# A reordered front, per-group expert gates and an interleaved square root in a graph and expert kernel on one core

**Profiler page.** The page is one execution under the profiler, slowest core; times in us unless marked ns, Lnnn a source line. Parts: engine busy times, 40 slices in busy tenths (PEclk is TensorE's granted clock), DMA queues, the critical chain, the costliest instruction groups (busy, mean ns, idle before and its releaser), DMA issues.

```text
span 2177.5 us, 27641 instructions
## 1 busy us (share of the span) xinstructions
PE 1715.0 (79%) x7584; PEld 1170.5 (54%) x7584; DVE 977.1 (45%) x2209; ACT 451.5 (21%) x994; POOL 1309.2 (60%) x1285
## 2 busy tenths in 40 slices
PE   1634798999999400999488898888945899999996
PEld 1534565777777300444233333333325788888885
DVE  8966799411111465555166666656665111111110
ACT  1544553222222100222000000000002232233321
POOL 0377787777777767777577777777730233333331
PEclk9855899999999755999755555666555899999998
DMA  7310000122221132663333333333353576677664
GB/s 183 123 38 7 3 4 15 33 61 48 65 45 44 38 131 83 211 203 137 108 105 105 105 105 106 104 106 104 105 116 111 154 199 188 192 200 193 194 195 122
DMA packets 196712, 239.01 MB, mean 110 GB/s; under 512 B 61182, under 2 KB 157123, under 8 KB 196195
## 3 DMA queue, kind: packets, MB, share of 16 engines
q1 hardware_dynamic: 127730, 146.29, 21.2%
q0 software_dynamic: 55792, 78.77, 16.2%
q10 hardware_dynamic: 13120, 13.11, 1.8%
HBM read 168.74 MB, written 68.19 MB: 109 GB/s over the span
## 4 chain that ended last, share of the span: by engine, by line
POOL 35%; PE 31%; issue 13%; DVE 11%; DMA 7%; ACT 2%; DVEq 0%; SPq 0%; POOLq 0%; ACTq 0%
POOL arena L648 14%; POOL pay L630 11%; PE psum L1196 10%; PE psum L1208 10%; POOL rec_c L609 9%; DMA arena<-tab_rel,arena 4%; PE psum L973 2%; PE psum L1157 1%; DVE arena L1563 1%; POOL arena L636 1%; PE psum L1084 1%; PE psum L1022 1%; DMA tab_val<-rows 1%; DVE got L1317 1%; PE psum L1186 1%
## 5 line engine op out<-in xcount | busy, mean ns | idle before, releaser
L1157 PE MATMUL psum<-arena,hot 128*128 128x256 f32 x832 | 449.3, 655 | 103.1 <-DMA arena<-tab_rel,arena 81.5
L609 POOL DMA_INDIRECT rec_c<-arena x392 | 421.0, 1074 | 119.5 <-issue 119.5
L648 POOL DMA_INDIRECT arena<-tab_rel,arena x416 | 393.3, 945 | 142.4 <-issue 103.6
L1157 PEld LDWEIGHTS psum<-arena,hot 128*128 128x128 f32 x832 | 196.1, 290 | 356.5 <-DMA arena<-tab_rel,arena 142.0
L630 POOL DMA_INDIRECT pay<-tab_src,src_sorted x256 | 243.3, 950 | 82.7 <-issue 77.7
L670 POOL DMA_INDIRECT acc_out<-arena,slot_ids x64 | 101.9, 1592 | 282.4 <-DVE arena L1945 184.0
L1609 DVE TENSOR_SCALAR hot<-psum,arena 128x128 f32<-128x128 f32 x416 | 170.2, 410 | 185.2 <-PE psum L1157 176.8
L1196 PE MATMUL psum<-arena 128*128 128x256 f32 x1024 | 228.0, 381 | 0.8 <-ACT arena L899 0.8
L1208 PE MATMUL psum<-arena 128*128 128x256 f32 x1024 | 226.3, 379 | 0.0
L1196 PEld LDWEIGHTS psum<-arena 128*128 128x128 f32 x1024 | 195.7, 191 | 28.0 <-ACT arena L899 1.2
L1208 PEld LDWEIGHTS psum<-arena 128*128 128x128 f32 x1024 | 192.1, 190 | 24.8
(11 more groups left out here) (391 smaller groups left out, 1813.2 us busy)
## 6 DMA issues: line engine op xcount, KB each, us to landing
arena<-in_L_ffn_W SPq DMA_DIRECT2D x64, 1024.0 KB, 5.4
tab_rel<-arena SPq DMA_DIRECT2D x104, 256.0 KB, 2.3
tab_y<-arena ACTq DMA_DIRECT2D x20, 640.0 KB, 3.4
arena<-tab_y SPq DMA_DIRECT2D x20, 640.0 KB, 9.4
arena<-tab_rel,arena POOLq DMA_INDIRECT x416, 2.8
rec_c<-arena POOLq DMA_INDIRECT x392, 2.2
arena<-in_L_ffn_W SPq DMA_DIRECT2D x8, 512.0 KB, 5.5
pay<-tab_src,src_sorted POOLq DMA_INDIRECT x256, 2.4
```

Of the source, the lines that this page charges most:

```text
L609: pool.indirect_dma_start(rec_c, bass.IndirectOffsetOnAxis(ap=pk[:, c, 3:4].bitcast(I32), axis=0), pk[:, c, :], None).then_inc(slot, 16)
L648: pool.indirect_dma_start(rel_rows[:, j % 16, :], None, tab_rel, bass.IndirectOffsetOnAxis(ap=index_rel[:, j:j + 1], axis=0)).then_inc(slo ...
L1157: pe.matmul(ps[q % 4][:, 0:D], hot[:, q % 4, :], rel_rows[:, w * 8 + q, :], start=True, stop=True).then_inc(s("rel_spread"), 1)
```

**Old kernel.**

| | us |
| --- | --- |
| median of 3 runs | 2180.5 (2180.09 to 2181.09) |
| the profiled execution, its own time | 2179.27 |
| its span | 2177.5 |
| GpSimd busy | 1309.2 (60%) |
| TensorE busy | 1715.0 (79%) |
| VectorE busy | 977.1 (45%) |
| ScalarE busy | 451.5 (21%) |

**Task.**

```python
x = x + _L0_gnn_ref(_layernorm(x, axis=-1), edge_index, L0_gnn_weight, L0_gnn_attn_l, L0_gnn_attn_r)
x = x + _L0_ffn_ref(_layernorm(x, axis=-1)[None], ...)[0]
x = x + _L1_gnn_ref(_layernorm(x, axis=-1), edge_weight, L1_gnn_weight, src, dst, edge_type_8)
x = x + _L1_ffn_ref(_layernorm(x, axis=-1)[None], ...)[0]
# _L0_ffn_ref: a graph attention over 32768 edges and the self loops scores 4 experts; all 4 are computed
a_src = (h * att_src).sum(-1)
a_dst = (h * att_dst).sum(-1)
e = jax.nn.leaky_relu(a_src[src] + a_dst[dst], negative_slope=0.2)
...
topk_s, topk_i = jax.lax.top_k(scores, TOP_K)
w = jax.nn.softmax(topk_s, axis=-1)
...
# _L1_gnn_ref
transformed = jnp.einsum('ni,rio->rno', h, weight)
msg = transformed[edge_type, edge_src] * norm[:, None]
agg = jax.ops.segment_sum(msg, edge_dst, num_segments=h.shape[0])
return jax.nn.relu(agg)
# _L1_ffn_ref: top 2 of 8 experts
gate_logits = xf @ Wg + bg
top_w, top_i = jax.lax.top_k(gate_logits, TOP_K)
```

**Modification.** In the front, VectorE takes the statistics of X ahead of the counts of edges per block, forms the attention weights while ScalarE takes the square root, and forms the counts by adding halves three times before a shorter reduction. The numbers and block one-hots of the second graph's edges are made between the last score statistics and the score copies, and the node scores after the fifth group of lane one-hots. The gates of the dense experts are made per group of tiles, from the sum gathers of that group: group 0 ahead of the relation products, group 1 after the first two norms, the others inside the loop over tiles. Fourteen scatters move from c4 to c3. The load of sorted_c moves from SyncE's queue, where it stood ahead of the last three tiles' stores, to ScalarE's, after its loop. In the last gate, ScalarE copies 14 tiles before the square root, the choice of experts is made for 20 tiles and then for the rest, the running counts take one scan in place of eight, and a token's number takes one product in place of two.

```diff
-        SCATTERS = {"a1": 12, "a2": 6, "a3": 6, "c1": 60, "c2": 64, "c3": 66, "c4": CC - 214}
+        SCATTERS = {"a1": 12, "a2": 6, "a3": 6, "c1": 60, "c2": 64, "c3": 80, "c4": CC - 228}
...
+        halves = part(B0, NB, CC // 2, dt=BF16)
+        quarters = part(B0 + NB * CC // 4, NB, CC // 4, dt=BF16)
+        eighths = part(B0, NB, CC // 4, dt=BF16)[:, :, 0:CC // 8][:, :, 0:CC // 8]
...
-                    if t == NT - 3:
-                        all_landed("c4")
-                        sp.wait_ge(s("acc_done"), E0 * NB)
-                        sp.dma_start(sorted_c, rec_c.rearrange("(p t) r -> p t r", p=P)).then_inc(s("sorted_in_c"), 16)
...
-                with act.Fori(1, NT // 2 - 1) as i:
+                with act.Fori(1, 7) as i:
+                    both(i, False, False)
+                std(k)
+                with act.Fori(7, NT // 2 - 1) as i:
...
+            def weights_self(g):
+                lo, hi = score_group(g)[0], score_group(g)[-1] + 1
+                exp_of(scale2[:, lo:hi], f"self_exp{g}")
+
+            def weights_top(g):
+                lo, hi = score_group(g)[0], score_group(g)[-1] + 1
+                act.wait_ge(s("asked"), ASKS[f"std_agg{g}"])
+                act.activation(gy[:, lo:hi], gy[:, lo:hi], ACT.Sqrt, bias=eps[:, 0:1]).then_inc(s("answered"), 1)
+                exp_of(gates[:, lo:hi, 0:E0], f"top_exp0_{g}")
...
+            weights_self(0)
+            weights_top(0)
...
+            weights_self(1)
+            weights_top(1)
             for t in range(NT):
+                g, a = t // BIG_TILES, t % BIG_TILES
                 if t + 1 < NT:
                     rel_turned(t + 1)
                 rel_kept(t)
-                if t % BIG_TILES == 2 and t // BIG_TILES + 1 < GROUPS:
-                    rel_std(t // BIG_TILES + 1)
-
-            std("gate")
+                if a == 2 and g + 1 < GROUPS:
+                    rel_std(g + 1)
+                if a == 3 and g + 2 < GROUPS:
+                    weights_self(g + 2)
+                if a == 4 and g + 2 < GROUPS:
+                    weights_top(g + 2)
+
+            for q in range(16):
+                act.wait_ge(s(f"got{q}"), END["c4"][q])
+            act.wait_ge(s("acc_done"), E0 * NB)
+            act.dma_start(sorted_c, rec_c.rearrange("(p t) r -> p t r", p=P)).then_inc(s("sorted_in_c"), 16)
...
-            bucket_counts()
...
                     val_turn(t + 1)
                 val_product(t)
+                if t == 3:
+                    bucket_counts()
...
-                if n in (0, 16, 32):
-                    pe.wait_ge(s("slot_hots"), n // 16 + 1)
-                mm = pe.matmul(ps[2][:, 0:2 * UNITS], lane_hot[:, n // 4, :, n % 4], id_parts[:, n // 4, :, n % 4],
+                if n // 4 in SLOT_PARTS and n % 4 == 0:
+                    pe.wait_ge(s("slot_hots"), SLOT_PARTS.index(n // 4) + 1)
+                mm = pe.matmul(ps[2][:, 0:UNITS], lane_hot[:, n // 4, :, n % 4], id_parts[:, n // 4, :, n % 4],
...
-                ch(red(row_cnt[:], ohv, AX.X, ALU.add))
+
+            def bucket_rows():
+                ch(tt(halves, ohv[:, :, 0:CC // 2], ohv[:, :, CC // 2:CC], ALU.add))
+                ch(tt(quarters, halves[:, :, 0:CC // 4], halves[:, :, CC // 4:CC // 2], ALU.add))
+                ch(tt(eighths, quarters[:, :, 0:CC // 8], quarters[:, :, CC // 8:CC // 4], ALU.add))
+                ch(red(row_cnt[:], eighths, AX.X, ALU.add))
...
+                for c0 in range(0, CB, 64):
+                    ch(tt(hot_blk[:, c0:c0 + 64, :], blk_b[:, c0:c0 + 64].unsqueeze(2).to_broadcast([P, 64, NB]),
+                          ps[7][:, 0:NB].unsqueeze(1).to_broadcast([P, 64, NB]), ALU.is_equal))
...
+            def node_scores():
+                dve.wait_ge(s("score_copied"), NT)
+                terms = pay[:].rearrange("p c r -> p (c r)")[:, 0:NT * SC].rearrange("p (t c) -> p t c", c=SC)
+                for o, a in ((nodes[:, :, SC:SC + SH], asrc_b), (adm5[:, :, 0:SH], adst_b)):
+                    ch(tt(terms, nodes[:, :, 0:SC], a[:].unsqueeze(1).to_broadcast([P, NT, SC]), ALU.mult))
+                    ch(red(o.rearrange("p t h -> p t h"), terms.rearrange("p t (h e) -> p t h e", e=E0), AX.X, ALU.add))
+                ch(dve.memset(adm5[:, :, SH:SH + 1], 1.0))
+                dve.sem_inc(s("nodes_ready"), 1)
...
                         dve.wait_ge(s("lane_mm"), g - 1)
                     lanes_of(g)
+                    if g == 4:
+                        node_scores()
...
                 ch(tsc(var[:], var[:], 1.0 / D, None, ALU.mult))
                 dve.scalar_tensor_tensor(out=var[:], in0=tmpn[:], scalar=0.25, in1=var[:], op0=ALU.mult, op1=ALU.add).then_inc(s("asked"), 1)
+                if k == "val":
+                    attention_weights()
...
                     ch(dve.scalar_tensor_tensor(out=shift[:], in0=mean[:], scalar=-1.0, in1=rstd[:], op0=ALU.mult, op1=ALU.mult))
                     dve.sem_inc(s("val_rstd"), 1)
+                    bucket_rows()
+                    bucket_starts()
                     for n in range(NB + 1):
...
                 if g > 0:
                     score_norms(g - 1)
                 score_stats(g)
+            edge_numbers()
             score_norms(GROUPS - 1)
-            dve.wait_ge(s("score_copied"), NT)
+            edge_blocks()
+            edge_places()
             fe = nodes[:, :, 0:SC]
-            big = term_prods
-            for o, a in ((nodes[:, :, SC:SC + SH], asrc_b), (adm5[:, :, 0:SH], adst_b)):
-                ch(tt(big, fe, a[:].unsqueeze(1).to_broadcast([P, NT, SC]), ALU.mult))
-                ch(red(o.rearrange("p t h -> p t h"), big.rearrange("p t (h e) -> p t h e", e=E0), AX.X, ALU.add))
-            ch(dve.memset(adm5[:, :, SH:SH + 1], 1.0))
-            dve.sem_inc(s("nodes_ready"), 1)
-            dve.wait_ge(s("edges_in"), 32)
-            edge_places()
...
+            def self_weights(g):
+                lo, hi = score_group(g)[0], score_group(g)[-1] + 1
+                n = hi - lo
+                for t in range(lo, min(hi, NB)):
+                    dve.wait_ge(s(f"got{t % 16}"), START["sum"][t % 16] + 16 * (t // 16 + 1))
+                seg_max, both_max, own = node_sum[:, lo:hi, EDGE:RES], gx[:, lo:hi, 0:SH], small2[:, lo:hi]
+                ch(tt(seg_max, seg_max, has[:, lo:hi].unsqueeze(2).to_broadcast([P, n, SH]), ALU.mult))
+                ch(tt(seg_max, seg_max, gy[:, lo:hi].unsqueeze(2).to_broadcast([P, n, SH]), ALU.add))
+                ch(tt(both_max, seg_max, own, ALU.max))
+                ch(tt(scale2[:, lo:hi, 0, :], seg_max, both_max, ALU.subtract))
+                ch(tt(scale2[:, lo:hi, 1, :], own, both_max, ALU.subtract))
+                dve.sem_inc(s("asked"), 1)
+                dve.wait_ge(s("answered"), ASKS[f"self_exp{g}"])
+                theirs, mine = scale2[:, lo:hi, 0, :], scale2[:, lo:hi, 1, :]
+                total, agg, den = node_sum[:, lo:hi, 0:SC], agg_b[:, lo:hi, 0:SC], agg_b[:, lo:hi, SC:EDGE]
+                ch(tt(den, node_sum[:, lo:hi, SC:EDGE], theirs, ALU.mult))
+                ch(tt(den, den, mine, ALU.add))
+                ch(tt(heads(total), heads(total), theirs.unsqueeze(3).to_broadcast([P, n, SH, E0]), ALU.mult))
+                ch(tt(heads(agg), heads(fe[:, lo:hi]), mine.unsqueeze(3).to_broadcast([P, n, SH, E0]), ALU.mult))
+                ch(tt(agg, agg, total, ALU.add))
...
+            def gate_weights(g):
+                lo, hi = score_group(g)[0], score_group(g)[-1] + 1
+                n = hi - lo
...
+                ag, den, one, feg = agg_b[:, lo:hi, 0:SC], agg_b[:, lo:hi, SC:EDGE], gy[:, lo:hi], fe[:, lo:hi]
+                ch(tsc(den, den, 1e-16, None, ALU.add))
+                ch(dve.reciprocal(small2[:, lo:hi], den))
...
+                dve.sem_inc(s("asked"), 1)
+                dve.wait_ge(s("answered"), ASKS[f"std_agg{g}"])
+                ch(dve.reciprocal(one, one))
...
+                ch(tt(gt, gt, one.unsqueeze(2).to_broadcast([P, n, E0]), ALU.mult))
...
+            self_weights(0)
+            gate_weights(0)
             for a in range(3):
                 mix_step(0, a)
             rel_norm(0)
             rel_norm(1)
+            self_weights(1)
+            gate_weights(1)
             for t in range(NT):
                 if t + 2 < NT:
                     rel_norm(t + 2)
                 rel_kept(t)
-                if t // BIG_TILES + 1 < GROUPS:
-                    mix_step(t // BIG_TILES + 1, t % BIG_TILES)
+                g, a = t // BIG_TILES, t % BIG_TILES
+                if g + 1 < GROUPS:
+                    mix_step(g + 1, a)
+                if a == 3 and g + 2 < GROUPS:
+                    self_weights(g + 2)
+                if a == 4 and g + 2 < GROUPS:
+                    gate_weights(g + 2)
...
+            def choose(lo, hi):
...
+                def pick_first(values, best, c):
+                    top = at_top[:, lo:hi, :]
```

(97 more changed lines are left out.)

118 lines of the change are left out of this document (36 added, 82 removed).

**Predicted.** The prediction took VectorE's own work to bound the front, with GpSimd's stream and TensorE's products both ending near 1045. Its sum was 2180.5 - 25 (relation gathers) - 18 (last gate) = 2137.5 us; predicted 2138, range 2124 to 2156.

**Outcome.** Change in run time: -1.5%.

The kernel takes 2147.2 us after the change (median of 4 runs, 2145.09 to 2148.57), beside 2180.8 us before on the same chip (2180.09 to 2182.01): a ratio of 0.9845, 95% interval 0.9827 to 0.9862. It is 33.6 us faster. The forecast was 42.5 us faster, 2138 us; the time lies within the range. The profiled execution after took 2145.09 us, the fastest of its four, with a span of 2142.9 us beside 2177.5 before.

A forecast was written before the change was run, and what follows sets the result against it.

The forecast's parts named there:

- The front: From the start until the sources are known: VectorE's own work counts; 15 us off that time.
- The 3 us that the cheaper count was to give: VectorE's work ahead of its first mix at 103.62: the cheaper count of edges gives some 3 us.
- the values gathered earlier once the norms come first: GpSimd's value gathers in the front: earlier with the norms first; no size given.
- The middle: GpSimd's wait of 10.36 us for the sums: 14 scatters fill it, last scatter 15 + 10 = 25 us earlier.
- the front's term: The 15 us off the time at which the sources are known, counted in the last scatter's 25 us.
- The gate work among the products: TensorE's relation products: per-group gates start them some 35 us earlier, later groups' gates halt them about 25 us in all.
- The feared other side: Gates halt relation products 14 us per group, ScalarE exchanges double that: relation gathers 30 us later, about 2190 us; slower 0.03.
- The relation gathers: Their start, after last scatter and relation products both end near 1045: about 25 us earlier, at 1060.
- the hand-over: From last scatter to relation gathers: stores no longer behind the load of sorted_c, which ended GpSimd's wait of 15.98 us.
- The last gate: Waits for ScalarE's square root and last copy go, choosing twice costs 3 us, scan and number products give 4: 18 us.
- the stages that were to keep their lengths: Source gathers, dense experts, the 416 relation gathers and the 32 expert blocks: lengths unchanged.

**Why the prediction was right in direction and too large by 9 us.**

**What made the kernel faster.** Two causes bring nearly all of the 34.6 us between the spans. First, GpSimd's stream of 723 small transfers (25 gathers of values, 392 scatters, 25 segment starts, 256 source and 25 sum gathers), which sets the end up to the relation gathers, lost its inner waits. It waited 4.97 us ahead of the source gathers and 10.36 us ahead of the sum gathers; both waits are 0.30 us of issue now, and the last scatter comes 14.7 us earlier. The hand-over from the last scatter to the relation gathers fell by a further 4.4 us: 19.1 us in all. With the 14 scatters alone put back where they were, the kernel took 2153.58 us; with the load of the sorted edges alone back in SyncE's queue, 2152.67 us. Second, the last gate fell by 16.4 us, 10.7 of it because ScalarE's square root runs among the gate tiles and not ahead of the copies. With that square root alone put ahead of the copies, the kernel took 2159.16 us, VectorE waited 11.03 us for the copies again and the gate took 75.34 us instead of 64.61.

**The front: the wrong step.** The prediction took VectorE to bound the front and took 15 us off the time at which the sources are known. VectorE had them 11.7 us earlier (365.68, before 377.35). The 3 us that the cheaper count was to give ahead of the first mix did not come: the mix started at 103.50, before 103.62, since VectorE, with the statistics first, idled 4.73 us for X. And the transfers that need the sources started only 5.1 us earlier (373.01, before 378.11; in four other kernels with this front 2.4 to 3.9 us earlier), because GpSimd was still scattering. GpSimd's wait there had been 4.97 us, and no more than about that could be had: as long as GpSimd's own transfers up to there stay the same, a gain of VectorE ahead of a wait of 4.97 us is worth 4.97 us. That wait stood in the trace of before, and the prediction did not use it. With the front alone put back, VectorE lost 11.1 us at the segment ends and the relation gathers started only 6.0 us later, of which up to 2 us are the spread between two traces; the kernel took 2151.20 us.

**What would have made the front worth more.** The prediction had the values gathered earlier once the norms come first. They were gathered 2.35 us later. SyncE issued its first store of values at 46.20 us, behind 14 parameter loads that took its queue 13.90 us, while TensorE had its first value product at 36.18; TensorE then idled 11.23 us, and its first products after that took 1.97 us in place of 1.06, at half the clock, which is about what the 2.35 us are. With the 14 loads put behind the stores the first value gather started at 75.53 in place of 88.06 and the kernel took 2142.61 us, 5 us below the change as it is. Whether the order of the queue or the DMA engines, which the loads kept busy, did most of that was not separated. The Trainium skill, "DMA: Bandwidth & Descriptors", section "Issuing engines are not separate DMA queues", says that initiating DMAs on several engines saves only the sequencer's time to initiate them, usually small beside the transfer. The trace agrees on the size of an issue, 0.35 us beside 4.5 us to landing for the load of the sorted edges, but the saving was larger: with that load alone back on SyncE the hand-over took 16.86 us instead of 12.57, 4.3 us more, because the load's wait for the last scatter then held 12 stores behind it, of which only three are left with the load on ScalarE.

**The middle: the order right, the size off.** Filling GpSimd's wait of 10.36 us with 14 scatters was to bring the last scatter forward by 15 + 10 = 25 us. It came 14.7 us earlier; the missing 10 are the front's term, used once more. The filling itself worked: with the scatters alone distributed as before, GpSimd waited 6.09 us for the sums, and its last scatter started 7.7 us later, about 5.6 of them between the first source gather and the last scatter. The wait put back is smaller than 10.36: the store of the sums was issued 10.6 us earlier than before the change (785.28, before 795.87), while GpSimd's own stream, without the wait ahead of the source gathers, came up only some 4 us earlier.

**The gate work among the products: mis-sized to the safe side.** The products were to start 35 us earlier and be halted for 25 us. They started 30.9 us earlier and were halted for 9.1 us (198.3 us in place of 189.2; 201 to 203 us in the five other kernels with these groups, so 12 to 14 us there), so they ended 21.7 us earlier, at 1038.9, and 14.5 us ahead of the last scatter. Only a part of that could count: with the gates alone done at once again, the products ended 24 us later, the kernel took 2150.83 us, and the relation gathers started 6.3 us later, as the load of the sorted edges, behind ScalarE's loop over the tiles, was issued at 1061.83 in place of 1055.68. The feared other side, halts of 14 us in each group, did not come. TensorE waited once for each of the four later groups, 2.45, 2.10, 1.88 and 2.08 us; for one of them VectorE's gate work was about 10.5 us, and most of it ran beside TensorE's products. The forecast had also taken 184 us for the products as they were, which is TensorE's busy time in them; from first to last they had taken 189.2.

**The relation gathers** were forecast 25 us earlier, at 1060. They were 19.1 us earlier, at 1065.93: 14.7 from the last scatter and 4.4 from the hand-over. The prediction had named the hand-over but given it no term of its own, and so one miss covered a part of the other, by luck. Nor did the last stores come free of the load of the sorted edges, as it had them: VectorE, in its program's order, converted the loaded indices (1060.24) ahead of copying the last products, ready since 1038.9, and the last three stores were issued from 1061.70. By an estimate from these rows some 5 us are left there, which no run tried.

**The last gate** was forecast at 18 us and gave 16.4.

**The sum**: -19.1 - 16.4 + 0.9 for the two stages in between and behind = -34.6 us, where -43 was forecast. The front's 10 us that GpSimd could not use are more than the whole difference of 8.4; the hand-over's 4.4 us, which had no term, made up for part; the last gate fell 1.6 short, and the stages that were to keep their lengths took 0.9 more.

**The counts.** The three halvings and a short reduction take 6.4 us, the one reduction took 10.36: 4900 bf16 sums in 2.71 us are 0.55 ns each, the reduction of 9800 in 10.36 us is 1.06 ns each. That agrees with the Trainium skill, "VectorE: DVE Perf Modes", section "The perf-mode tier table (the rule you actually need)", where a tensor_tensor in bf16 has a doubled rate and tensor_reduce none. These 4 us reached nothing: with the statistics ahead of the count, VectorE idled 4.73 us for X, and its first mix started when it had before. No run had them alone.

**What stays open.** The first value gather starts between 87.7 and 90.2 us in the five kernels whose front is the same (the change and four of the experiments), later than before in all of them. In the change's trace the products at half the clock account for 2.45 us, beside the 2.35 us; in two of the others, whose first store was issued at 48.4 and 48.6 us and not at 46.2, the wait for it ended 2.3 and 2.6 us later, which is not explained. The landmarks of the change come from its fastest execution (2145.09 us, median 2147.2), and another trace of the same program up to the relation gathers has them 2.1 us later, so that the worth of each part is known to about 2 us. The single parts put back, one at a time, raise the ratio by 0.0009, 0.0025, 0.0011, 0.0054 and 0.0027 (front, scatters, gates, square root, load of the sorted edges), 0.0126 together of the change's 0.0155; intervals of 0.0017 to either side lie around each, so the first and the third are seen in the traces' landmarks and not in the times alone.

**What to carry to other kernels.**

Where one engine issues a long stream of small transfers at a fixed pitch, count the waits inside that stream: they are the most that any work ahead of it can give, and the gain of another engine is cut off at each of them. Move independent transfers into such a wait, and start the stream as early as its first data allow, which includes the order of loads and stores in the queue that feeds it. An activation that needs a statistic from a slower engine belongs among the copies, not ahead of them. Within one engine's program, a step that waits for a late load belongs behind the copies that others wait for.

**What the runs showed of the hardware that was not expected.**

A short row of mostly small loads can hold a queue for long: the 14 loads of biases took SyncE's queue 13.90 us in one kernel and 13.76 in another, 0.43 to 2.66 us each (median 0.68), though 12 of them move 2 or 4 KB. The DMA engines' share was 0.95 from 42 to 48 us, and a store issued right behind took 6.6 us until the engine that waited for it went on, beside 3 us with the loads moved away.

With one wait of 11.23 us, from 42.5 to 53.8, TensorE's granted clock fell from 1.00 to means of 0.61 from 44 to 54 us and of 0.71 from 54 to 64, and a group of four value products took 1.97 us in place of 1.06.

The choice of experts written with its columns in another order, as bf16, took 1.08 us where the same 208 elements in their natural order had taken 0.37; the single scan that this order allows took 0.59 us where eight had taken 1.94.
